# A DMA that adds in place of two GpSimd sums, and GpSimd forming nearly every product o, in a fused normalise, mix and attention kernel

## The diff under test

- After both half outputs of a pair are copied to `ys` (now two buffers of a whole pair), GpSimd begins one DMA with `accum_op=ALU.add` that adds the 128 x 1024 block onto the image, in place of two `tensor_tensor` sums. Each DMA adds 16 to one of two semaphores (even and odd pairs). ScalarE waits for the sum of pair p - 2 before it copies into the buffer of pair p, and SyncE's stores wait on both semaphores.
- GpSimd forms o for all pairs from 3 up to four before the last (before: 2 in 5), and does so ahead of ev; ScalarE copies q for each of these.
- At the end of a stage with one image, the last pair's output goes to `ys` and its sum is a DMA too; in the last stage one half tile is still summed on GpSimd.
- TensorE does the group norm and bias matmuls of image 3 a little later in their rounds. `key_t` and `row` share memory with `e0` and `v0`.

```diff
@@ -94,10 +94,8 @@
         four = five[:, 0:3 * GROUP].rearrange("p (k m) -> p k m", k=GROUP)
         vec = sb("vec", 6)
         g0, b0, g1, b1, g2, b2 = (vec[:, i:i + 1] for i in range(6))
-        row = sb("row", 2 * C)
         g_row, b_row = sbs("g_row b_row", C)
         wm_t, exp_b = sb("wm_t", C), sb("exp_b", IC)
-        key_t = sb("key_t", HID)
         value_t = sb("value_t", HJ * C)
         qkv_t, qkv_even, qkv_odd = sbs("qkv_t qkv_even qkv_odd", 3 * IC)
         qkv_g = qkv_even, qkv_odd
@@ -138,9 +136,10 @@
 
         e = sbs("e0 e1", TILE)
         vv = sbs("v0 v1", TILE)
+        key_t, row = e[0], vv[0][:, 0:2 * C]
         ev, o, q_copy = sbs("ev0 ev1", TILE), sbs("o0 o1", TILE), sb("q_copy", TILE)
         rec, ratio = sbs("rec0 rec1", TILE), sbs("ratio0 ratio1", TILE)
-        ys = sbs("ys0 ys1", TILE)
+        ys = sbs("ys0 ys1", 2 * TILE)
 
         bank = [ctx.enter_context(nc.psum_tensor(f"bank{i}", [C, TILE], F32)) for i in range(8)]
         small = bank[1]
@@ -170,8 +169,9 @@
         qkv_ready, bias_done, bias_ready = sems("qkv_ready bias_done bias_ready")
         k_half, v_half, q_half, kb_done, vb_done, qb_done, den_done, num_done, ob_done = sems(
             "k_half v_half q_half kb_done vb_done qb_done den_done num_done ob_done")
-        e_ready, v_ready, ev_ready, q_ready, rec_ready, ratio_ready, o_ready, ys_ready, y_ready, last_y_ready = sems(
-            "e_ready v_ready ev_ready q_ready rec_ready ratio_ready o_ready ys_ready y_ready last_y_ready")
+        e_ready, v_ready, ev_ready, q_ready, rec_ready, ratio_ready, o_ready, ys_ready, pool_y_ready, last_y_ready = sems(
+            "e_ready v_ready ev_ready q_ready rec_ready ratio_ready o_ready ys_ready pool_y_ready last_y_ready")
+        summed = sems("summed_even summed_odd")
 
         GN_DVE = 4
 
@@ -203,6 +203,12 @@
             b, t = divmod(n, TILES)
             at = (b % 2) * PIXELS + t * TILE
             return xs[:, at:at + TILE]
+
+        def pair_at(n):
+
+            b, p = divmod(n, PAIRS)
+            at = (b % 2) * PIXELS + p * 2 * TILE
+            return xs[:, at:at + 2 * TILE]
 
         def late_t1(n):
 
@@ -257,11 +263,16 @@
 
         def on_pool(p, pairs):
 
-            return p % 5 in (1, 3) and 3 <= p < pairs - 4
+            return 3 <= p < pairs - 4
 
         def copies_before(b, p, pairs):
 
             return b * sum(on_pool(i, PAIRS) for i in range(PAIRS)) + sum(on_pool(i, pairs) for i in range(p))
+
+        def ys_half(p, r):
+
+            at = (r + p) % 2 * TILE
+            return ys[p % 2][:, at:at + TILE]
 
         def rounds_before(b):
 
@@ -271,6 +282,12 @@
 
             if count > 0:
                 eng.wait_ge(sem_, b * PAIRS * each + count)
+
+        def wait_sum(eng, b, p):
+
+            n = b * PAIRS + p
+            if n >= 0:
+                eng.wait_ge(summed[n % 2], (n // 2 + 1) * 16)
 
         EARLY, LATE = 7 * 16, 4 * 16
         ROWS, RAW, SCALED, ROUNDED, BIASES, SETUP = 3, 5, 6, 7, 9, 11
@@ -303,7 +320,8 @@
 
             def store(b, i):
 
-                sp.wait_ge(y_ready, b * TILES + (i + 1) * (TILES // CHUNKS))
+                for parity in summed:
+                    sp.wait_ge(parity, (b * CHUNKS + i + 1) * 16)
                 sp.dma_start(out[b, :, bass.ts(i, CHUNK)], columns(b, i)).then_inc(stored, 16)
 
             sp.wait_ge(first_loaded[-1], 16)
@@ -333,11 +351,11 @@
                 sp.dma_start(dst, src).then_inc(stored, 16)
 
             for pair in (PAIRS - 4, PAIRS - 3):
-                sp.wait_ge(y_ready, (IMAGES - 1) * TILES + pair * 2 + 2)
+                wait_sum(sp, IMAGES - 1, pair)
                 store_tiles(pair * 2, 2)
             sp.wait_ge(last_y_ready, 1)
             store_tiles(TILES - 4, 1)
-            sp.wait_ge(y_ready, (IMAGES - 1) * TILES + (PAIRS - 2) * 2 + 1)
+            sp.wait_ge(pool_y_ready, 1)
             store_tiles(TILES - 3, 1)
             sp.wait_ge(last_y_ready, 2)
             store_tiles(TILES - 1, 1)
@@ -586,6 +604,19 @@
                 def pair_round(p):
 
                     first = p == OPENING
+                    if p == PAIRS:
+                        pe.wait_ge(qkv_ready, b + 2)
+
+                    need(e_ready, p)
+                    project_half(k_bank, 1, p, 0).then_inc(k_half, 1)
+                    if not first:
+                        second_mix(p - 1)
+
+                    need(v_ready, p)
+                    project_half(v_bank, 2, p, 0).then_inc(v_half, 1)
+                    if not first:
+                        second_output(p - 5)
+
                     if images > 1 and p == 6:
                         free_output(p - 4, 0)
                         group_norm(b + 1, 1, bank[0])
@@ -593,19 +624,6 @@
                         free_output(p - 4, 0)
                         pe.wait_ge(gn_dve, (norms_before(b + 1, 1) + 1) * GN_DVE)
                         biases(bank[0], b + 1)
-                    if p == PAIRS:
-                        pe.wait_ge(qkv_ready, b + 2)
-
-                    need(e_ready, p)
-                    project_half(k_bank, 1, p, 0).then_inc(k_half, 1)
-                    if not first:
-                        second_mix(p - 1)
-
-                    need(v_ready, p)
-                    project_half(v_bank, 2, p, 0).then_inc(v_half, 1)
-                    if not first:
-                        second_output(p - 5)
-
                     free_query(p - 3)
                     project_half(q_bank, 0, p - 3, 0).then_inc(q_half, 1)
                     pe.wait_ge(k_half, rounds_before(b) + p - OPENING + 1)
@@ -859,8 +877,8 @@
                 act.wait_ge(bias_ready, b + 1)
                 def sum_copy(p, r):
 
-                    need(y_ready, (p - 1) * 2 + r + 1, 2)
-                    copy(p, r, ys[r][:, :], bank[r][:, :])
+                    wait_sum(act, b, p - 2)
+                    copy(p, r, ys_half(p, r), bank[r][:, :])
 
                 for p in range(pairs + 1):
                     if pair_on(p, 5, pairs):
@@ -899,11 +917,12 @@
                     f(warm[:, :], vec[:, 0:1], ACT.Silu)
                     relu(g - 3, 0)
                     for h in range(2):
-                        need(y_ready, (pairs - 3) * 2 + h + 1, 2)
-                        copy(pairs - 2, h, ys[h][:, :], (bank[7], bank[2])[h][:, :])
+                        wait_sum(act, b, pairs - 4)
+                        copy(pairs - 2, h, ys_half(pairs - 2, h), (bank[7], bank[2])[h][:, :])
                     silu(g - 1)
                     for h in range(2):
-                        copy(pairs - 1, h, e[h][:, :], (bank[4], bank[7])[h][:, :])
+                        wait_sum(act, b, pairs - 3)
+                        copy(pairs - 1, h, ys_half(pairs - 1, h), (bank[4], bank[7])[h][:, :])
                     scaled(g)
                 else:
                     need(ob_done, (pairs - 1) * 2, 2)
@@ -977,16 +996,11 @@
                         wait(pool, rstd_ready[0], n + LAG - 2)
                     tt(shift[2][:, :], minus_mean[2][:, :], rstd[2], ALU.mult).then_inc(shift_ready[2], 1)
 
-            def add_half(b, p, h, source):
-
-                pool.wait_ge(ys_ready, (b * PAIRS + p) * 2 + h + 1)
-                y = tile_at(b * TILES + p * 2 + (h + p) % 2)
-                tt(y, y, source[:, :], ALU.add).then_inc(y_ready, 1)
-
-            def add_y(b, p):
-
-                for h in range(2):
-                    add_half(b, p, h, ys[h])
+            def add_pair(b, p):
+
+                pool.wait_ge(ys_ready, (b * PAIRS + p) * 2 + 2)
+                nc.gpsimd.dma_start(pair_at(b * PAIRS + p), ys[p % 2][:, :], accum_op=ALU.add)\
+                  .then_inc(summed[p % 2], 16)
 
             def step(g):
 
@@ -1011,9 +1025,7 @@
                     powers(-1, g)
                 square(n4, 1)
                 if behind:
-                    add_half(g // TILES - 1, PAIRS - 1, 0, e[0])
-                if behind_layer_1(g - 1):
-                    add_half(g // TILES - 1, PAIRS - 1, 1, e[1])
+                    add_pair(g // TILES - 1, PAIRS - 1)
                 if starts_layer_1(g):
                     square(n4, 2)
                     square(n4, 3)
@@ -1032,7 +1044,12 @@
                     second_norm(g - 1)
                 for p in range(pairs + 1):
                     if pair_on(p, 5, pairs):
-                        add_half(b, p - 5, 1, ys[1])
+                        add_pair(b, p - 5)
+                    if on_pool(p - 3, pairs):
+                        need(ratio_ready, p - 2)
+                        need(ob_done, (p - 4) * 2, 2)
+                        pool.wait_ge(q_ready, copies_before(b, p - 2, pairs))
+                        tt(o[(p - 3) % 2][:, :], q_copy[:, :], ratio[(p - 2) % 2][:, :], ALU.mult).then_inc(o_ready, 1)
                     if pair_on(p, 0, pairs):
                         need(num_done, p - 1)
                         need(e_ready, p + 1)
@@ -1043,23 +1060,16 @@
                         third_shift(g - 2, True)
```

(22 more changed lines are left out.)

## The computation

```python
q, k, v = (einsum('jc,bct->bjt', W, xf) for W in (Wq, Wk, Wv))   # C = 128 -> IC = 64
ek = exp(k); eB = exp(B)
num = einsum('ji,bit->bjt', eB, ek * v)
den = einsum('ji,bit->bjt', eB, ek)
out = einsum('oj,bjt->bot', Wm, q * (num / den))
x = x + out            # with xf = group norm of x
```

## Baseline

| | |
|---|---|
| median of 3 runs | 1590.57 us |
| profiled execution: its time, its span | 1590.7 us, 1588.9 us |
| busy share PE, DVE, ACT, POOL | 97%, 89%, 85%, 87% |
| granted TensorE clock over the span | 0.999 of full speed |
| L1269 reciprocal, all | x64, 3349 ns each, 214.4 us |
| L984 GpSimd sum onto xs, all | x120, 1279 ns each, 150.7 us |
| L573 matmul records in the 12 full rounds of image 0 | x288 (24 a round) |
| L353 matmul records of o, ev, e for its 16 pairs | x128, x64, x64 (8, 4, 4 a pair) |
| L1259 o and L1275 ratio on DVE, there | 702 ns, 683 ns each |
| stores of 512 KB, loads of 1 MB: issue to landing | 2.6 us, 4.8 us (medians) |

### Profiler output for the unedited kernel

One profiled execution on the slowest core, in us unless ns is written; L12 is line 12 of the kernel. 1 busy time (PEld: TensorE's weight loads), 2 busy tenths in 40 slices (PEclk: granted clock), 3 DMA queues, 4 the chain that ended last, 5 costly groups with the idle time before them and its releaser, 6 DMA issues.

```text
span 1588.9 us, 30586 instructions
## 1 busy us (share of the span) xinstructions
PE 1540.2 (97%) x8510; PEld 982.5 (62%) x8510; DVE 1409.6 (89%) x4695; ACT 1347.3 (85%) x2858; POOL 1383.1 (87%) x1639
## 2 busy tenths in 40 slices
PE   2899999999999999999999999999999999999998
PEld 1677777777436777777544777777777777763332
DVE  7699999988999999988899999998888888868998
ACT  2899999999668999999866999999999999974664
POOL 1799999999799999999888999999999999975997
PEclk9999999999999999999999999999999999999999
DMA  8300000000253000000046100000000000000323
GB/s 315 139 1 1 1 1 1 1 1 1 80 213 133 1 1 1 1 1 1 1 156 216 54 2 1 1 1 1 1 1 1 1 1 1 1 1 27 133 107 160
DMA packets 13221, 70.23 MB, mean 44 GB/s; under 512 B 1664, under 2 KB 3072, under 8 KB 6144
## 3 DMA queue, kind: packets, MB, share of 16 engines
q1 hardware_dynamic: 12048, 67.61, 11.4%
q10 hardware_dynamic: 1008, 0.70, 0.1%
HBM read 34.74 MB, written 33.55 MB: 43 GB/s over the span
## 4 chain that ended last, share of the span: by engine, by line
PE 87%; POOL 7%; DVE 2%; issue 2%; ACT 1%; DMA 1%; SPq 0%; POOLq 0%; DVEq 0%; ACTq 0%
PE bank L410 28%; PE bank L357 14%; PE bank L353 14%; PE bank L399 9%; PE bank L400 9%; PE bank L401 9%; PE bank L573 3%; POOL xs L984 3%; POOL ev L1040 3%; POOL o L1050 1%; DVE gn_in L1076 1%; DMA xs<-x 1%; DVE rec L1269 1%; ACT normed L754 0%; SPq L285 0%
## 5 line engine op out<-in xcount | busy, mean ns | idle before, releaser
L935 POOL TENSOR_TENSOR kk<-kk 128x512 f32<-128x512 f32 x512 | 533.3, 1042 | 56.3 <-ACT kk L775 56.3
L410 PE MATMUL bank<-kk,value_t 128*128 128x512 f32 x1024 | 522.5, 593 | 0.0
L775 ACT ACTIVATE kk<-bank,bias_kr 128x512 f32<-128x512 f32 x512 | 336.4, 681 | 7.7 <-PE bank L401 5.6
L399 PE MATMUL bank<-z_hi,wkr_hi 128*128 128x512 f32 x640 | 325.3, 508 | 0.3
L400 PE MATMUL bank<-z_hi,wkr_lo 128*128 128x512 f32 x640 | 252.8, 395 | 0.0
L401 PE MATMUL bank<-z_lo,wkr_hi 128*128 128x512 f32 x640 | 251.8, 393 | 0.0
L963 POOL TENSOR_TENSOR rstd<-moment,minus_half 128x8 f32<-128x8 f32 x123 | 201.4, 1637 | 20.0 <-DVE moment L1134 19.8
L1269 DVE RECIPROCAL rec<-bank 128x512 f32<-128x512 f32 x64 | 214.4, 3349 | 2.8 <-PE bank L353 2.8
L754 ACT ACTIVATE normed<-t,shift,rstd 128x128 f32<-128x128 f32 x512 | 211.7, 502 | 2.7 <-POOL shift L978 2.7
L1223 DVE SCALAR_TENSOR_TENSOR bank<-th,bank 128x512 f32<-128x512 f32 x128 | 89.1, 696 | 126.0 <-PE bank L410 126.0
L357 PEld LDWEIGHTS bank<-cst,normed 128*128 128x128 f32 x1024 | 128.0, 141 | 88.3 <-issue 66.5
(11 more groups left out here) (105 smaller groups left out, 3344.9 us busy)
## 6 DMA issues: line engine op xcount, KB each, us to landing
out<-xs SPq DMA_DIRECT2D x30, 1024.0 KB, 3.9
xs<-x SPq DMA_DIRECT2D x24, 1024.0 KB, 4.8
xs<-x SPq DMA_DIRECT2D x15, 512.0 KB, 11.6
out<-xs SPq DMA_DIRECT2D x2, 512.0 KB, 2.6
out<-xs SPq DMA_DIRECT2D x4, 256.0 KB, 2.3
xs<-x SPq DMA_DIRECT2D x2, 256.0 KB, 9.3
key_t<-w_key_t ACTq DMA_DIRECT2D x1, 256.0 KB, 8.0
value_t<-w_value_t SPq DMA_DIRECT2D x1, 256.0 KB, 11.1
```

What stands on the lines that cost most here:

```text
L399: mm(dst, wkr_hi[:, w], z_hi[:, :], start=True, stop=False)
L410: mm(bank[5][:, :], value_t[:, piece(j)], kk[:, j * TILE:(j + 1) * TILE], start=(j == 0), stop=(j == HJ - 1)).then_inc(v_done, 1)
L775: f(kk[:, j * TILE:(j + 1) * TILE], bank[3 + j % 2][:, :], ACT.Relu, bias=bias_kr[:, j:j + 1]).then_inc(relu_ready, 1)
L935: tt(k, k, k, ALU.mult).then_inc(k_ready, 1)
```

## Timing with the edit

New time over old: 1.023, so slower.

The changed kernel takes 1626.84 us (median of 4 runs, 1625.23 to 1629.78) against 1590.63 us (4 runs): a ratio of 1.023, 95% interval 1.0218 to 1.0242. It is 36.2 us slower. The profiled execution took 1626.55 us, its span is 1624.8 us.

What follows compares the result with a forecast made beforehand. Three engines were taken as balanced at about 4.43 us a round, with TensorE's 4.30 us the floor after the change. At most 7 us gained, less 1 us at each of two crossings, gave about -5 us: 1585.5 us, range 1580 to 1603.

Steps and rivals of the forecast that it cites:

- TensorE becomes the floor: Layer 1's 52 steady rounds: TensorE limits at 4.30 us instead of 4.43, saving 0.13 us each, 7 us at most.
- The prediction's limit for VectorE: Steady rounds before the change: 3.35 + 0.68 us, plus 0.70 in three of five pairs, makes 4.45 us.
- A sum lands in 4 to 6 us by itself: Last stage, DMA share 0.27: ScalarE meets the result about one and a half rounds after issue, so it fits.
- The guess from its reads and writes: Each DMA sum reads two operands and writes one; from plain transfer times it was expected to take 4 to 6 us.
- The failed step: First two stages: the -5 us sum charged nothing for DMA throughput running out there; that stood only as the slower side.
- the way to the other side: First two stages, DMA share 0.47 and more: throughput runs out, sums take 7 us or more; slower had chance 0.25.
- The price of that way: First two stages: ScalarE, then TensorE wait for sums, some 1 us in 24 rounds and more at the crossings.
- The 1610 us: Whole kernel's time if the first two stages run out of DMA throughput; slower had chance 0.25.
- The two crossings from layer 1 back to layer 0: ScalarE waits for whole transfers, not 1.28 us sums, before freeing TensorE's banks: 1 us lost at each.
- The range, 1580 to 1603 us: Whole kernel's predicted range around 1585.5 us; faster by over 0.2% 0.54, within 0.2% 0.21, slower 0.25.

## Afterwards

### Why the prediction was wrong

The prediction said that the kernel would win about 5 us, because VectorE and GpSimd are relieved and TensorE becomes the limit; it measured 36.2 us slower (1626.84 us against 1590.63 us).

The main cause: the new sums overload the DMA engines in the first two of layer 1's three stages, those of images 0 and 1, in which the finished image is stored and the image after next loaded. The 62 DMA sums took 10.3% of the 16 engines' time over 1624.8 us, 2.7 us of all 16 each; the plain loads and stores moved 67.61 MB in 11.4%, so that a 1 MB transfer takes 2.9 us and a sum, of half its size, nearly as much. The 8 stores and 8 loads of such a stage want 46 us and its 16 sums 43 us, 89 us in all, beside a stage that lasted about 76 us before the change. They can't spread over all of it: from the first store, at about 426 us, to 500 us the engines' busy share rose from 0.57 to 0.97. From 450 to 500 us the sums landed in 8.7 us in place of the 4.6 us that one takes alone, ScalarE, with two buffers, waited for them, and TensorE for the banks that ScalarE empties. With seven of eight loads held back until the stage's stores were done, and nothing left out, the changed kernel took 1597.8 us in place of 1626.8 us; with every sum cut to half its columns it took 1596.6 us.

Point by point:

- TensorE becomes the floor, at 4.30 us a round. Right: a round of the last stage (one pair of tiles) went from 4.43 to 4.29 us, and the stage gained 5.5 us. Of these, 3.0 us lie in 23 steady rounds, 0.13 us each as predicted; the other 2.5 us came in the five rounds ahead of them, for which the prediction had no term, and in which TensorE's group norm and bias matmuls of image 3 also moved; no run separates that. And the reason was too broad. The prediction counted both moves, the sums off GpSimd and the product o off VectorE. With o formed by the old rule and the DMA sums kept the rounds were 4.29 us all the same, and the whole took 1628.6 us. The prediction's limit for VectorE, 4.45 us, was too high as a sum of single durations: in that run a round in which VectorE formed o took 4.43 us, where the durations add to 4.73, and the others 4.05 us; over three of the one and two of the other kind that is 4.28 us. The limit that held before was GpSimd's, with 58% of the chain of waits over five rounds of the kernel before.
- A sum lands in 4 to 6 us by itself, and that fits in the last stage. Right: 4.6 us alone, a median of 5.2 us in the last stage, and no gap on TensorE from 1486 to 1602 us. It fits with less to spare than the prediction's text suggests: the DMA engines' share there is 0.89. The guess from its reads and writes, that it costs more than a plain transfer, was right too: the sums' queue moved 32.51 MB in 10.3% of the span, the queue of loads and stores 67.61 MB in 11.4%. Collectives: The Full Stack in the Trainium skill, section "The bandwidth ceiling: the fold count and why AG ≠ RS ≠ AR", says of ReduceScatter, whose add is done in the DMA engines, that it is not the add but the second source read that halves the rate. This trace agrees on the rate, with 194 GB/s of all engines for the sums, within SBUF, against 365 GB/s for the loads and stores, to and from HBM; whether the add by itself costs nothing it can't show.
- The failed step: the prediction took as its likeliest case that the first two stages have room for the sums too. It had what it needed to see that they don't. The last stage's 110 GB/s at a share of 0.27 make 2.6 us of all engines for 1 MB; a sum of 512 KB priced at as much, every 4.3 us, adds 0.6 to the share. On the 0.47 of image 0's stage that is over 1, and 0.97 to 1.00 is what the runs showed, with sums that landed in 8.7 us and 11 us lost in each of the two stages. On the 0.27 of the last stage it is 0.87, and 0.89 was measured. The overload stood in the text as the way to the other side, with a chance of 0.25, and should have been the forecast.
- The price of that way, some 1 us in each of the 24 steady rounds of the first two stages, was right as a total: the two stages lost 11.0 and 10.9 us. By rounds it was not: most rounds lost nothing, and one in each stage lost 5.9 and 5.6 us. The 1610 us that it gave left out most of the rest, which is the next two points.
- The two crossings from layer 1 back to layer 0, put at 1 us each, cost 4.8 and 7.3 us. At the first ScalarE waited four times for sums, 12.1 us together, at a DMA share of 1.01 (481 to 500 us). With the loads held back the crossings cost 0.6 and 1.5 us.
- The end of the kernel, from the last reciprocal on, was missing from the sum. The last stores stand in line behind the last DMA sum, which lands some 5 us after its issue, where GpSimd's additions took 1.28 us each: 6.5 us. With the fourth and third pair from the end added by GpSimd again the kernel took 1621.5 us, and this end was 5.1 us shorter.
- The range, 1580 to 1603 us, had no working at either end: the rounds alone give 1584 us, and the high end lay 7 us below the 1610 us that the text itself gave for the overload.

What stays open: TensorE's clock fell while it waited, which is part of what each stall cost, and no run separates it. The stretch up to the first reciprocal was 0.8 us longer in the changed kernel's trace, but 0.3 us shorter to 0.2 us longer in the traces of the experiments, which carry the same start; that looks like scatter between executions and was not tested.

With the loads rearranged, and the last pairs of the stages and the kernel's end added by GpSimd, the changed kernel took 1589.9 us against 1590.5 us, with an interval of 0.9992 to 1.0012: the loss is gone, the traces point to no other cost, and the interval leaves room for less than 2 us of one. It doesn't win either. Image 1's stage still takes 4.0 us more than before, by its trace where its first load runs beside a sum, which no run tested, and that, with 1.1 us more at the end of the kernel, eats the last stage's gain of 5.5 us.

### What to carry to other kernels

A sum moved from an engine to an accumulating DMA isn't free work: price it, by what was measured here, at two plain transfers of its size, add it to what the DMA engines already carry in that stage, and compare that with the length of the stage, stage by stage. Here the stage with stores alone came to a share of 0.89 and gained 5.5 us; the stages with stores and loads came to 0.97 and more and lost 11 us each. And look at every place where something waits for a single sum, at the ends of stages above all, since there 1.3 us of an engine becomes 5 us and more of latency. Move other transfers in time before you give the idea up, but ask of each moved one who waits for it.

### What the runs showed of the hardware

- An accumulating DMA of 512 KB within SBUF, begun by GpSimd, kept GpSimd 0.86 us, took 2.7 us of all 16 engines and landed in 4.6 us alone and up to 11.3 us in a crowd. The shortest landing was 4.4 us, and 3.2 us where the sums had half the columns: an estimate from these two is that some 2 us of a sum's latency do not depend on its size.
- Sums landed in a median of 5.2 us, and TensorE had no gap, where the DMA engines' share was 0.89 (1486 to 1602 us); where it was 0.97 over a stretch (426 to 500 us) TensorE was idle for 10 us of 74. With the loads held back the share over the same stretch was 0.90, and TensorE was idle for 2 us.
- In the stretch from 450 to 500 us the sums' queue q0 and the queue q1 of loads and stores each had about half of the engines' time (49.1% and 48.5%) while both had work. The sums were slowed, and so were the stores, to 10.2 us for 1 MB (3.9 us in the median of the kernel before).
- TensorE's granted clock fell from 1.00 to 0.94 and 0.90 in the two windows of image 0's stage (412 to 465 and 465 to 500 us) in which it waited for ScalarE. In one stretch, after a wait of 2.23 us that ended at 472.2 us, it was 0.50, which is 1.2 GHz. The window, and two groups of four like records in the changed kernel, at 476 and at 484 us (start us, duration us):

```profile
475.00:479.00 4.00, 4.00 (x16) 0.77 (x16) 3.84 (x2) 1.29 (x3) 2.39 (x3) 0.50 1.02 388
...
476.01 1.98 PE L371 MATMUL bank<-xs,qkv_even 128*64 128x512 f32 x4
...
483.72 1.08 PE L371 MATMUL bank<-xs,qkv_even 128*64 128x512 f32 x4
```

The first took almost twice as long as the second. With the loads held back the clock was 1.00 in both windows of image 0's stage.
